# Attention and routed FFN on one core: rounding of the FFN's middle values moved from VectorE to ScalarE, ranks in another PSUM bank, slots later, per-chunk waits in the first down group, one gate pass

## The chip, the cores and the metric

The kernel is one program on one core of a Trainium2 chip. The metric is the device time of one execution in microseconds (us); less is better. PE is TensorE, PEld its weight load, DVE VectorE, ACT ScalarE, POOL GpSimd, SP the engine that issues most DMAs.

## The reference, cut to what matters

```python
x = x + attention(layernorm(x), ctx, ctx, mask, ...)       # 8 batches of 512 tokens, width 256, 16 heads, 64 keys
xf = layernorm(x).reshape(-1, 256)                          # 4096 tokens
top1 = argmax(softmax(xf @ gate_w.T))                       # 2 experts
h = relu(masked @ w1[e] + b1[e])                            # 256 -> 1024, for each expert; masked = xf where top1 == e, else 0
routed = sum over e of (h @ w2[e] + b2[e])                  # a token masked out of an expert still gets the constant relu(b1) @ w2 + b2
shared = relu(xf @ sw1 + sb1) @ sw2 + sb2                   # for all tokens
out = x + routed + shared
```

All data are float32. The kernel splits each operand of a large product in a rounded float32r part ("high") and the remainder ("low"), and adds three products: high by high, high by low, low by high.

## The kernel before, in words

**Attention stage.** A loop over the batches b. In it every engine works through a list of steps whose order is written out by hand in a function `attention(b, ...)` of its own, and engines meet at counting semaphores. The attention of batch b and the shared FFN of batch f = b - 1 are woven together, so that matmuls of the FFN (`up`, `down`) stand between the steps of the softmax. PE's order in a batch: transpose the FFN's input rows (`shared_in_T`, L1059), scores of tile 1, `up` 0, 1, 2, `probs_T` 0 (L1002), scores 2, `up` 3, `values` 0 (L1019), `probs_T` 1, scores 3, `up` 4, 5, `rank`, `values` 1, `probs_T` 2, `up` 6, `values` 2, `probs_T` 3, `up` 7, `values` 3, then `down` 0 (L1103), `z_T`, `down` 1, the next batch's query transposes, `project_out`, `project_q`, `down` 2, scores 0 of the next batch, `down` 3.

**Softmax of a 128-token tile.** DVE takes the minimum of the scores with a mask cap (L654, `v_min`) and the row maximum (L657), POOL subtracts it (L340), ACT takes the exponential (L462), PE transposes the probabilities, ACT copies them from PSUM (L469), PE multiplies by the values, DVE normalises (L662, L664, `v_zn`).

**FFN's middle values.** Each of eight `up` chunks (6 matmuls, L1081) leaves 128x512 values in a PSUM bank. ACT reads them with ReLU and bias into `hf` (two buffers, L488, `a_hf`); the bank is then free for a later chunk: the chunk after next in the attention stage (2 banks), the fourth after it in the routed stage (4 banks). DVE copies `hf` to the rounded `hh` (L733, `v_hh`) and subtracts into `hl` (L735, `v_hl`). A `down` group is 24 matmuls, three for each chunk, into one accumulator; the first group of a batch or tile waits at its start until seven chunks are split, and for the eighth before its last three matmuls.

**Routing.** DVE multiplies each row with the two gate vectors (L704, eight passes of 128x256 in a batch) and compares the two sums (`choose`, L710). PE counts ranks with six small matmuls (`rank`) into the first columns of PSUM bank 6 (`ranks`), which is also the bank of `values` 0 and 2. So `rank` stands after the first `normalise`, and `values` 2 waits for `slots` (`v_slot`, wait at L1013), in which DVE reads the ranks and makes the rows' places. POOL then scatters the batch's rows by indirect DMA into `sorted_rows` (L351).

**Tail and routed stage.** After the last batch its shared FFN runs alone, then a loop over nine tiles of the sorted rows, the last of half size. In each: eight `up`, the transposes of the next tile's rows, four `down` groups into four banks. SP loads the expert's weights and rows; ACT and DVE split the weights (L482, L744); POOL gathers the residual rows, adds the constants (L410) and scatters the results to the output (L417).

## Time and profile before

| | |
|---|---|
| time, three runs | 680.95, 681.43 (median), 686.31 us |
| span of the profiled execution | 679.5 us, 12226 instructions |
| lowest and median run less that span | 1.45 and 1.93 us |
| busy, share of the span | PE 91%, PEld 81%, DVE 81%, POOL 42%, ACT 36% |
| granted clock of TensorE, mean | 0.956 |
| chain that ended last | PE 58%, DVE 22%, issue 15% |

A total for the profiled execution itself isn't given beside its span; what lies around the span is taken from the runs as above. In the rows below, a time in square brackets is idle time of that engine before the instruction, with what ended it. "L733" is a line of the kernel. A window's row is its start and end, its length, then busy time and number of instructions of PE, PEld, DVE, ACT and POOL, the granted clock as a share of full speed, the DMA engines' busy share and GB/s.

### The profile page before, as it was taken

Reading aid. Unit: us, or ns where it says so; the run is one execution under the profiler, and the core shown is the slowest. Engines: PE = TensorE matmul, PEld = TensorE weight load, DVE = VectorE, ACT = ScalarE, POOL = GpSimd, SP = SyncE. Lnnn points to the kernel's source line nnn. Section 1 sums busy time; section 2 is a strip of 40 time slices with the busy share of each in tenths; the row PEclk is TensorE's granted clock in tenths of the full one; section 3 lists DMA queues with packets and bytes.
Section 4 is the critical chain, followed back from the end, with each engine's and each line's share of the span. In section 5 each row is a group of like instructions: output and inputs, shape, how many; then the busy total and the mean of one; then the engine's idle time right before and its main releaser. Section 6 shows DMA issues by size and latency. Waiting matters only on the chain.

```text
span 679.5 us, 12226 instructions
## 1 busy us (share of the span) xinstructions
PE 620.1 (91%) x4204; PEld 548.9 (81%) x4204; DVE 553.7 (81%) x1162; ACT 244.0 (36%) x341; POOL 282.6 (42%) x224
## 2 busy tenths in 40 slices
PE   5976889979999989989999999989999999999993
PEld 3775679869879879869979879778888888898793
DVE  4888997997999999997999995976768668768770
ACT  2352332352243252252243242245245235334430
POOL 3364244235136225225136132123675647557471
PEclk9997789998989989997999999999999999999997
DMA  7698100000000000000000000155542551552410
GB/s 248 245 234 196 63 14 20 31 0 31 31 0 31 31 0 31 31 0 31 31 0 31 31 1 32 40 187 218 193 170 101 197 199 56 204 186 98 165 43 13
DMA packets 25782, 58.85 MB, mean 87 GB/s; under 512 B 4704, under 2 KB 16992, under 8 KB 22944
## 3 DMA queue, kind: packets, MB, share of 16 engines
q1 hardware_dynamic: 19568, 44.77, 19.7%
q0 software_dynamic: 4896, 12.87, 5.5%
q10 hardware_dynamic: 1296, 0.93, 0.5%
q8 instruction: 12, 0.20, 0.1%
q14 instruction: 10, 0.08, 0.0%
HBM read 40.27 MB, written 17.60 MB: 85 GB/s over the span
## 4 chain that ended last, share of the span: by engine, by line
PE 58%; DVE 22%; issue 15%; ACT 1%; DMA 1%; DVEq 0%; POOLq 0%; SPq 0%
PE ps L1103 27%; PE ps L1081 10%; DVE hh L733 7%; PE ps L1019 5%; PE ps L1041 4%; DVE SC L654 4%; PE ps L969 3%; DVE Zn L704 3%; DVE hl L735 2%; PE ps L989 2%; PE ps L1002 2%; PE ps L1059 1%; PE ps L950 1%; PE ps L1028 1%; PE ps L1117 1%
## 5 line engine op out<-in xcount | busy, mean ns | idle before, releaser
L488 ACT ACTIVATE hf<-ps,b_cur 128x512 f32<-128x512 f32 (+1 forms) x136 | 91.7, 675 | 180.4 <-PE ps L1081 123.1
L340 POOL TENSOR_TENSOR SC<-SC,mx 128x1024 f32<-128x1024 f32 x32 | 63.2, 1975 | 203.1 <-DVE mx L657 203.1
L735 DVE TENSOR_TENSOR hl<-hf,hh 128x512 fp32r<-128x512 f32 (+1 forms) x136 | 129.0, 949 | 4.7
L1103 PE MATMUL ps<-odd_w2h,hh 128*128 128x256 f32 x384 | 110.3, 287 | 6.1 <-DVE hl L735 6.1
L1103 PE MATMUL ps<-odd_w2h,hl 128*128 128x256 f32 x384 | 107.9, 281 | 0.0
L1103 PE MATMUL ps<-odd_w2l,hh 128*128 128x256 f32 x384 | 107.8, 281 | 0.0
L733 DVE CAST hh<-hf 128x512 fp32r<-128x512 f32 (+1 forms) x136 | 73.5, 541 | 29.9 <-ACT hf L488 29.8
L1103 PEld LDWEIGHTS ps<-odd_w2h,hh 128*128 128x128 f32 x384 | 72.5, 189 | 8.5 <-issue 4.5
L1019 PEld LDWEIGHTS ps<-vcur,PT 128*128 128x128 f32 x512 | 65.3, 204 | 15.6 <-issue 12.0
L1019 PE MATMUL ps<-vcur,PT 128*128 128x34 f32 x512 | 66.5, 288 | 8.7 <-DVE slot_i L722 8.6
L1103 PEld LDWEIGHTS ps<-odd_w2l,hh 128*128 128x128 f32 x384 | 72.5, 189 | 0.3
L1103 PEld LDWEIGHTS ps<-odd_w2h,hl 128*128 128x128 f32 x384 | 72.4, 189 | 0.0
L1081 PE MATMUL ps<-x2h,odd_w1h 128*128 128x512 f32 x192 | 67.7, 435 | 0.8 <-ACT x2h L479 0.8
L1081 PE MATMUL ps<-x2h,odd_w1l 128*128 128x512 f32 x192 | 63.0, 410 | 0.0
L1081 PE MATMUL ps<-x2l,odd_w1h 128*128 128x512 f32 x192 | 62.2, 405 | 0.0
L469 ACT ACTIVATE PT<-ps 128x512 f32<-128x512 f32 x64 | 35.5, 596 | 41.1 <-PE ps L1002 41.1
L1081 PEld LDWEIGHTS ps<-x2h,odd_w1l 128*128 128x128 f32 x192 | 38.2, 199 | 9.5
L1081 PEld LDWEIGHTS ps<-x2l,odd_w1h 128*128 128x128 f32 x192 | 37.4, 195 | 9.9 <-DVE x2l L729 0.5
L1103 PE MATMUL ps<-even_w2h,hh 128*128 128x256 f32 x144 | 40.9, 284 | 4.0 <-DVE hl L735 2.7
L351 POOL DMA_INDIRECT sorted_rows<-row,slot_i x32 | 33.5, 1048 | 23.8 <-DVE slot_i L722 16.5
L462 ACT ACTIVATE SC<-SC 128x1024 f32<-128x1024 f32 x32 | 33.9, 1060 | 25.6 <-POOL SC L340 25.6
L1081 PEld LDWEIGHTS ps<-x2h,odd_w1h 128*128 128x128 f32 x192 | 34.9, 200 | 8.9 <-issue 1.3
(179 smaller groups left out, 1332.1 us busy)
## 6 DMA issues: line engine op xcount, KB each, us to landing
stage<-in_L_ffn_w_dram SPq DMA_DIRECT2D x18, 1024.0 KB, 5.8
sorted_rows<-fill SPq DMA_DIRECT2D x1, 4626.0 KB, 26.1
shared_region<-sorted_rows SPq DMA_DIRECT2D x9, 514.0 KB, 6.2
X<-in_x_dram SPq DMA_DIRECT2D x8, 512.0 KB, 3.8
resid<-X SPq DMA_DIRECT2D x8, 512.0 KB, 2.6
X<-in_L_ffn_w_dram SPq DMA_DIRECT2D x1, 2048.0 KB, 19.0
stage<-in_L_ffn_sw_dram SPq DMA_DIRECT2D x2, 1024.0 KB, 6.1
crow_cur<-crow SPq DMA_DIRECT2D x9, 128.0 KB, 2.0
```

Source lines behind the costliest of these rows:

```text
L340: g.tensor_tensor(sc, sc, mx[:, i % 2, :].unsqueeze(2).broadcast_to([P, H, KEYS]), ALU.subtract).then_inc(s["p_sub"], 1)
L351: g.indirect_dma_start(out=sorted_rows, out_offset=bass.IndirectOffsetOnAxis(ap=slot_i[:, j:j + 1], axis=0), in_=row[:, j, :], in_offset=N ...
L462: a.activation(SC[:, i % 2, :], SC[:, i % 2, :], ACT.Exp).then_inc(s["a_exp"], 1)
L469: a.activation(PT[:, 4 * hlf:4 * hlf + 4, :].rearrange("p a n -> p (a n)"), A[hlf], ACT.Copy).then_inc(s["a_PT"], 1)
L488: a.activation(hf[:, c % 2, 0:n], ps[:, up_bank(c, routed), 0:n], ACT.Relu, bias=b1_cur[:, c:c + 1]).then_inc(s["a_hf"], 1)
L654: v.tensor_tensor(sc, Sb.rearrange("p s (h k) -> p (s h) k", k=KEYS), cap[:, bass.ds(b * TB + i, 1), :].broadcast_to([P, H, KEYS]), ALU.mi ...
L733: v.tensor_copy(hh[:, c, 0:n], hf[:, c % 2, 0:n]).then_inc(s["v_hh"], 1)
L735: v.tensor_tensor(hl[:, c, 0:n], hf[:, c % 2, 0:n], hh[:, c, 0:n].bitcast(F32), ALU.subtract).then_inc(s["v_hl"], 1)
L1019: last = T.matmul(Zb[i % 2][:, ZW * r:ZW * r + ZW], PT[:, q, :], vcur[:, ZW * r:ZW * r + ZW], start=True, stop=True)
L1041: last = T.matmul(A[h][:, C * j:C * j + C], z[:, k, P * i:P * i + P], w[:, k, :], start=(n == 0), stop=(n == (1 if first else 3) * KC - 1))
L1081: last = T.matmul(ps[:, up_bank(c, routed), 0:width], at[kind][:, k, P * c:P * c + P], xx[:, k, 0:width], start=(n == 0), stop=(n == 3 * K ...
L1103: last = T.matmul(banks[d % len(banks)][:, 0:C], hid[:, c, P * d:P * d + P], at[kind][:, c, :], start=(n == 0), stop=(n == 3 * HC - 1))
```

## The change

- `hh` is written by ACT, with the same ReLU and bias read from the same PSUM bank as `hf`, directly after `hf`. DVE's copy is gone; it keeps the subtraction. The waits that free a bank are now on `a_hh`, that is on both reads.
- `ranks` lies in bank 2, one of the scores' banks. `rank` stands after `up` 6, and waits for the minimum of the fourth tile, which is the last read of the scores. `values` 2 has no wait for `slots`. The query transposes of the next batch, which write bank 2, wait for it instead.
- DVE's `slots` stands after the split of chunk 6, not of chunk 4.
- The first `down` group waits before each chunk's three matmuls for that chunk's split.
- The gate multiplies with the difference `gd` of the two gate vectors (one subtraction, made once), in four passes in place of eight, and compares with zero. In the tail it stands after `ffn_in_low`.

```diff
-        ranks = Zb[0][:, 0:TB + 1]
+        ranks = ps[:, 2, 0:TB + 1]
...
-                a.activation(hf[:, c % 2, 0:n], ps[:, up_bank(c, routed), 0:n], ACT.Relu, bias=b1_cur[:, c:c + 1]).then_inc(s["a_hf"], 1)
+                up_out = ps[:, up_bank(c, routed), 0:n]
+                a.activation(hf[:, c % 2, 0:n], up_out, ACT.Relu, bias=b1_cur[:, c:c + 1]).then_inc(s["a_hf"], 1)
+                a.activation(hh[:, c, 0:n], up_out, ACT.Relu, bias=b1_cur[:, c:c + 1]).then_inc(s["a_hh"], 1)
...
-            def gate(b, e):
+            def gate(b):
                 dve.wait_ge(s["v_row"], b * 4 + 4)
                 for i in range(TB):
-                    if e > 0:
-                        dve.wait_ge(s["v_gate"], b * 8 + i + 1)
-                    v.tensor_tensor_reduce(out=Zn[:, i, :], in0=row[:, i, 0:C], in1=gw_b[:, e, :], scale=1.0, scalar=0.0,
-                                           op0=ALU.mult, op1=ALU.add, accum_out=gsc[:, i, e:e + 1]).then_inc(s["v_gate"], 1)
+                    v.tensor_tensor_reduce(out=Zn[:, i, :], in0=row[:, i, 0:C], in1=gd[:], scale=1.0, scalar=0.0,
+                                           op0=ALU.mult, op1=ALU.add, accum_out=gsc[:, i:i + 1]).then_inc(s["v_gate"], 1)
...
             def hidden_split(f, c, n=S):
-                dve.wait_ge(s["a_hf"], f * 8 + c + 1)
-                v.tensor_copy(hh[:, c, 0:n], hf[:, c % 2, 0:n]).then_inc(s["v_hh"], 1)
-                dve.wait_ge(s["v_hh"], f * 8 + c + 1)
+                dve.wait_ge(s["a_hh"], f * 8 + c + 1)
                 v.tensor_tensor(hl[:, c, 0:n], hf[:, c % 2, 0:n], hh[:, c, 0:n].bitcast(F32), ALU.subtract).then_inc(s["v_hl"], 1)
...
                 if not first:
                     hidden_split(f, 0)
                     hidden_split(f, 1)
-                    gate(f, 0)
+                    gate(f)
                 masked_max(b, 2, first)
                 if not first:
                     hidden_split(f, 2)
-                    gate(f, 1)
                     choose(f)
...
                     hidden_split(f, 4)
-                    slots(f)
                     hidden_split(f, 5)
...
                     hidden_split(f, 6)
+                    slots(f)
                     normalise(b, 2)
...
+            v.tensor_tensor(gd[:], gw_b[:, 1, :], gw_b[:, 0, :], ALU.subtract).then_inc(s["v_gd"], 1)
...
-            gate(B - 1, 0)
             ffn_in_low(B - 1)
-            gate(B - 1, 1)
+            gate(B - 1)
             choose(B - 1)
...
                 if not first:
                     pe.wait_ge(s["v_min"], b * 4)
+                    if not isinstance(b, int) or b > 1:
+                        pe.wait_ge(s["v_slot"], b - 1)
...
-                if i == 2 and not first:
-                    pe.wait_ge(s["v_slot"], b)
...
-            def rank(f, normalised):
+            def rank(f, masked):
                 pe.wait_ge(s["v_sel"], f + 1)
-                pe.wait_ge(s["v_zn"], normalised)
+                pe.wait_ge(s["v_min"], masked)
...
                 if routed:
-                    pe.wait_ge(s["a_hf"], f * 8 + (c - 3))
+                    pe.wait_ge(s["a_hh"], f * 8 + (c - 3))
...
                 elif c >= 2:
-                    pe.wait_ge(s["a_hf"], f * 8 + c - 1)
+                    pe.wait_ge(s["a_hh"], f * 8 + c - 1)
...
             def down(f, d, at=odd_w, banks=U):
-                if d == 0:
-                    pe.wait_ge(s["v_hl"], f * 8 + 7)
...
                 for c in range(HC):
-                    if d == 0 and c == HC - 1:
-                        pe.wait_ge(s["v_hl"], f * 8 + 8)
+                    if d == 0:
+                        pe.wait_ge(s["v_hl"], f * 8 + c + 1)
...
                     up(f, 5)
-                    rank(f, b * 4 + 1)
                 values(b, 1, first)
                 probs_T(b, 2, first)
...
                     up(f, 6)
+                    rank(f, b * 4 + 4)
                 values(b, 2, first)
```

## Rows read from the trace of the kernel before

**Rows 1.** Windows, one per batch: length, busy us (count) of five engines, clock, DMA.

```profile
72.20:127.15 54.95, 52.21 (x355) 46.88 (x356) 48.02 (x114) 18.29 (x28) 18.23 (x14) 0.89 0.06 21
127.15:180.82 53.67, 50.15 (x357) 44.62 (x356) 47.77 (x115) 18.06 (x28) 18.44 (x14) 0.94 0.05 20
...
231.03:281.24 50.21, 48.06 (x357) 42.61 (x356) 47.31 (x115) 18.04 (x28) 18.45 (x14) 0.97 0.06 21
281.24:334.66 53.42, 49.98 (x357) 44.70 (x356) 47.54 (x114) 18.07 (x28) 18.46 (x14) 0.94 0.05 20
...
384.87:430.84 45.97, 43.50 (x325) 38.83 (x323) 37.29 (x86) 15.59 (x24) 12.66 (x9) 0.96 0.07 24
```

**Rows 2.** Timeline of PE in one batch: start, length, engine, line, operation, idle before.

```profile
248.63 0.17 PE L1050 MATMUL ps<-sel,tri 128*128 128x5 bf16 x1 [1.24 <-DVE Zn L664]
...
251.42 1.20 PE L1081 MATMUL ps<-x2h,odd_w1h 128*128 128x512 f32 x2
...
255.12 1.94 PE L1019 MATMUL ps<-vcur,PT 128*128 128x34 f32 x16 [0.80 <-DVE slot_i L722]
```

**Rows 3.** The chain of that batch: start, length, what.

```profile
257.98 1.40 PE ps L1081 x6
```

**Rows 4.** Stretches of that batch and of the 281.24 one, clock after POOL.

```profile
252.00:253.00 1.00, 1.00 (x4) 0.81 (x3) 0.97 (x2) 0.40 (x1) 0.99 (x1) 0.50 0.00 0
306.00:308.00 2.00, 2.00 (x12) 2.00 (x12) 1.97 (x7) 0.00 (x0) 1.68 (x2) 0.50 0.12 41
```

**Rows 5.** Waits of the whole trace: total, times, longest.

```profile
PE ps L1019 <- DVE slot_i L722: 8.6, 7, 2.1
```

**Rows 6.** Costliest groups of the page, DVE: busy, mean ns, idle before.

```profile
L735 DVE TENSOR_TENSOR hl<-hf,hh 128x512 fp32r<-128x512 f32 (+1 forms) x136 | 129.0, 949 | 4.7
...
L733 DVE CAST hh<-hf 128x512 fp32r<-128x512 f32 (+1 forms) x136 | 73.5, 541 | 29.9 <-ACT hf L488 29.8
```

**Rows 7.** Groups by line, DVE's gate.

```profile
L704 DVE CUSTOM_DVE_ANT_0 Zn<-row,gw_b 128x256 f32<-128x256 f32 x64 | 23.2, 416 | 0.0
```

**Rows 8.** Timelines of DVE in the batch of rows 2.

```profile
236.53 2.28 DVE L735 TENSOR_TENSOR hl<-hf,hh 128x512 fp32r<-128x512 f32 x1
...
239.17 0.69 DVE L735 TENSOR_TENSOR hl<-hf,hh 128x512 fp32r<-128x512 f32 x1
...
249.46 1.22 DVE L654 TENSOR_TENSOR SC<-ps,cap 128x1024 f32<-128x1024 f32 x1
```

**Rows 9.** Timeline of POOL, same batch.

```profile
236.24 2.02 POOL L340 TENSOR_TENSOR SC<-SC,mx 128x1024 f32<-128x1024 f32 x1 [2.00 <-DVE mx L657]
```

**Rows 10.** Timeline of ACT, same batch.

```profile
234.61 0.69 ACT L488 ACTIVATE hf<-ps,b_cur 128x512 f32<-128x512 f32 x1 [1.86 <-PE ps L1081]
235.19 1.05 ACT L462 ACTIVATE SC<-SC 128x1024 f32<-128x1024 f32 x1
```

**Rows 11.** Stretches of the tail and of the eight whole routed tiles.

```profile
430.84:459.58 28.74, 25.41 (x166) 22.22 (x167) 23.38 (x59) 11.53 (x14) 6.44 (x8) 1.00 0.39 133
459.58:655.55 195.97, 189.66 (x1220) 170.10 (x1219) 145.14 (x193) 80.79 (x96) 113.81 (x81) 1.00 0.44 157
```

**Rows 12.** PE: end of a tile without idle time, and a tile with.

```profile
482.96 0.64 PE L1081 MATMUL ps<-x2h,odd_w1h 128*128 128x512 f32 x2
...
570.38 0.38 PE L1103 MATMUL ps<-even_w2h,hh 128*128 128x256 f32 x1 [0.72 <-DVE hl L735]
```

**Rows 13.** PE at the shared tail's first down group.

```profile
447.14 0.39 PE L1103 MATMUL ps<-odd_w2h,hh 128*128 128x256 f32 x1 [2.50 <-DVE hl L735]
```

**Rows 14.** POOL at the tail: the gathered rows have landed.

```profile
452.86 0.19 POOL L398 COPY ids_even<-shared_region 128x4 int32<-128x4 int32 x1 [6.78 <-DMA shared_region<-sorted_rows]
```

**Rows 15.** Chain at the end: wait before the last tile's first down group.

```profile
661.31 1.31 issue
```

**Rows 16.** POOL's last scatters to the output.

```profile
661.92 0.99 POOL L417 DMA_INDIRECT out_dram<-Zn,ids_odd  x1 [0.30 <-issue]
...
669.88 0.97 POOL L417 DMA_INDIRECT out_dram<-shared_region,ids_even  x1 [1.80 <-DVE shared_region L917]
```

More of the change, by code:

```diff
@@ L126, in attention_and_routed_ffn @@
         gw_b = sb("gw_b", [P, E, C])
+        gd = sb("gd", [P, C])
         crow = sb("crow", [P, E, C])
@@ L156, in attention_and_routed_ffn @@
         rec = sb("rec", [P, 2, H])
-        gsc = sb("gsc", [P, TB, E])
+        gsc = sb("gsc", [P, TB])
         sel = sb("sel", [P, TB + 1], BF16)
@@ L177, in attention_and_routed_ffn @@
             p_ident p_dmask p_tabs p_fill p_vz p_kb p_xb p_sub p_rowid p_ids p_rgc p_sel0 p_wl
-            v_ctxT v_kT v_vb v_tok v_tokr v_cvec v_cap v_rb1 v_crow v_st1 v_mv1 v_rs1 v_xh v_min v_max v_x2l v_hh v_hl
+            v_ctxT v_kT v_vb v_tok v_tokr v_cvec v_gd v_cap v_rb1 v_crow v_st1 v_mv1 v_rs1 v_xh v_min v_max v_x2l v_hl
             v_rec v_zn v_y v_x1 v_st2 v_mv2 v_rs2 v_row v_gate v_sel v_sa v_sb v_slot v_rsum v_R v_exp
             v_expi v_w1l v_w2l
-            a_ctxT a_rbc a_wqo v_wqo v_xTl v_qTl v_ZTl a_xT a_qT a_exp a_PT a_ZT a_x2h a_hf a_w1h a_w2h
+            a_ctxT a_rbc a_wqo v_wqo v_xTl v_qTl v_ZTl a_xT a_qT a_exp a_PT a_ZT a_x2h a_hf a_hh a_w1h a_w2h
             t_ctx t_k t_v t_const t_T1 t_q t_s t_PT t_z t_ZT t_wo t_rank t_T2 t_up t_down""".split()
@@ L256, in routed_in @@
                 sp.dma_start(crow_cur[:], crow[:, bass.ds(e, 1), :].rearrange("p e c -> p (e c)")).then_inc(s["d_crow"], 16)
-                sp.wait_ge(s["a_hf"], t * 8 + 8 * B)
+                sp.wait_ge(s["a_hh"], t * 8 + 8 * B)
                 sp.dma_start(b1_cur[:], b1_c[:, bass.ds(e, 1), :].rearrange("p e j -> p (e j)")).then_inc(s["d_b1"], 16)
@@ L1092, in down @@
                     else:
-                        pe.wait_ge(s["a_hf"], f * 8 + 5 + d)
+                        pe.wait_ge(s["a_hh"], f * 8 + 5 + d)
                 elif d >= 2:
@@ L1096, in down @@
                 else:
-                    pe.wait_ge(s["a_hf"], f * 8 + 7 + d)
+                    pe.wait_ge(s["a_hh"], f * 8 + 7 + d)
                 n = 0
                 for c in range(HC):
-                    if d == 0 and c == HC - 1:
-                        pe.wait_ge(s["v_hl"], f * 8 + 8)
+                    if d == 0:
+                        pe.wait_ge(s["v_hl"], f * 8 + c + 1)
                     for hid, kind in ((hh, "2h"), (hh, "2l"), (hl, "2h")):
```

5 lines of the change are left out of this document (3 added, 2 removed).

## The prediction, made before the changed kernel was run

> **What bounds the kernel now.** I read four views in this order.
>
> First the windows, one for each batch of the attention stage, cut at the transposes of the FFN rows [rows 1]. Three batches last 50.21 us, two 53.4 to 53.7, the first 54.95; in the last, of 45.97, there is no next batch to prepare. PE and DVE are both busy for about 48 us of 50.21, so neither share says who leads.
>
> Second, PE's timeline inside a batch [rows 2]. It has two holes. `rank` stands idle for 1.24 us until DVE has normalised tile 0, and `values` 1 is queued behind it. `up` 6 starts at 251.42; at full clock it takes 1.40 [rows 3], so `values` 2 could start at 252.82, but starts at 255.12, after DVE's `slots`: 2.30 us. The waits show the second hole in all seven batches, up to 2.1 us of plain idle time [rows 5]. Part of the 2.30 is clock: from the first hole to the second the granted clock falls from full to 0.50, which is 1.2 in place of 2.4 GHz [rows 4]. In the batch from 281.24 it is still 0.50 at 306 to 308, 25 to 27 us into the batch [rows 4]; at that place the batch of rows 2 is back at full clock (its `up` 7 takes 1.40 at 257.98, rows 3). That is the 3.2 us by which the one exceeds the other.
>
> Third, why DVE is late. Of each chunk it makes two passes, a cast of 0.541 us and a subtraction of 0.949 in the mean [rows 6]. The subtraction alone takes 0.69, and 2.28 where POOL's subtraction of the row maximum runs [rows 8, 9]. The gate adds 64 passes of 0.416 [rows 7]. Slots and the fourth mask minimum (249.46, rows 8) stand behind all of that.
>
> Fourth, the routed stage: eight whole tiles in 195.97 us at full clock, 24.50 each [rows 11]. The first tile has no hole, and the next one's `up` begins at 482.96, after 23.38 us [rows 11, 12]; the others wait at their first `down` group for DVE's last splits (0.72 in rows 12).
>
> **The change, part by part.**
>
> *Holes of a batch.* `rank` now waits for the minimum of tile 3, behind `up` 6; `values` 1 follows `up` 5 directly: 1.24 us. `values` 2 doesn't wait for slots: 2.30 us, clock included. Together 3.54 a batch. This needs DVE to be early enough for the next thing that PE asks of it, the exponential of tile 3 for `probs_T` 3, which PE wants right after `values` 2: at 255.12 + 1.94 - 3.54 = 253.5 [rows 2]. Before the fourth minimum (249.46) DVE loses four casts and a gate pass: 4 x 0.54 + 4 x 0.416 = 3.8, so it is at 245.6. From there run minimum 1.22, maximum about the same, POOL 2.02 and ACT 1.05 [rows 8, 9, 10], 5.5 in all: 251.1. That leaves 2.4 us. The whole batch: DVE 47.31 less 8 x 0.541 and 4 x 0.416 is 41.3 us, PE 50.21 - 3.54 = 46.7. PE is the bound, with DVE 5 us below. Seven batches: 7 x 3.54 = 24.8 us.
>
> *The longer half-clock stretches.* Without the holes I expect no fall of the clock at this point: a batch with both holes has a mean clock of 0.97 [rows 1], and 3.4 us at half clock are 0.034 of 50.21, so its rest runs at full clock, mixtures of scores, transposes and values among it. The batches at 53.67, 53.42 and the first exceed 50.21 by 3.46, 3.21 and 4.74; of the last I count 3.4. Sum 10.1. Attention stage: 34.9 us.
>
> *ACT's second read.* A read lasts 0.69, and ACT's next instruction starts 0.58 after it [rows 10]. So `hf` and `hh` end 1.27 us after the matmuls of a chunk, and the bank must be free when the next `up` is through, 1.40 later. It fits by 0.13, less a semaphore's way. Where three or more `up` follow each other (in each batch and in the tail) I bound the wait at 0 to 0.1 us, about 20 times, and take 1.0 in all. In the routed stage four banks leave more room. ACT's load in a batch rises from 18.0 by 8 x 0.6 to 23 of 47 [rows 1]. Queued behind the longer reads are the exponentials and the copies of the probabilities, 0.6 to 1.2 late each; they have the 2.4 us above. The new `hh` doesn't wait for the subtraction, so `hf` of the chunk after next comes earlier.
>
> *Slots later.* POOL's scatter, SP's and POOL's indirect DMAs of it, and the overwriting of `row` at the batch's end wait for slots. Slots are one split later in the order, but the order is some 4 us ahead: they end about where they did. The query transposes that now wait for them come some 9 us later. Cost 0; if that cover were gone, the 0.5 us of the five small operations. The gate vectors' difference is one more operation of about 0.4 us at the start; taken as 0, 0.4 at most.
>
> *Per-chunk waits.* The eight waits of a group are satisfied one by one; the first matmul after a stall shows 0.38 [rows 12] where its group has 0.28, so 0 to 0.1 a group, 17 groups, taken as 0.
>
> *Tail.* The first shared `down` group stalls 2.50 us [rows 13]; the chunk waits remove that. What is late next: PE needs the first gathered rows for the transposes behind the second group, and these had landed only at 452.86 [rows 14], 5.7 us after that group began, about when two groups of 24 matmuls are through. They hang on the scatter, so on slots, which gain some 0.5 us from the gate. So 0.5 is won of 2.5 (bounds 0 and 2.5).
>
> *Routed stage.* On PE's side 195.97 - 8 x 23.38 = 8.9, and 1.3 before the last tile's first group [rows 15], 10.2 together. But POOL's chain of gathers and scatters doesn't depend on PE until its last two scatters. The one before them starts at 661.92 [rows 16]; with 0.99 each and 0.30 between, the last could start at 664.5 in place of 669.88: 5.4 us. I take 5.4, since no row shows POOL faster; 10.2 is the other bound.
>
> *Sum.* 34.9 - 1.0 + 0.5 + 5.4 = 39.8 us off the span of 679.5: 639.7. With 1.45 to 1.93 around it, and as 681.43 - 39.8, the median is **641.6 us**.
>
> **Two places where a page speaks.** The trace shows that a subtraction with both inputs in SBUF stands still beside POOL [rows 8, 9]; so the remaining half of the split keeps that cost, and only its victims move. The Trainium skill, "SBUF — State Buffer", section "Who interferes with whom", says the same as a rule: a DVE instruction with two SBUF inputs contends with a GpSimd instruction that reads SBUF. By that rule the one gate pass that stays is open to it too, which is rival 2 below. On the clock, the rows show only that it fell after 1.24 us of idle time and a stretch of values and transposes [rows 2, 4]. The Trainium skill, "TensorE: Matmul & The Clock Gate", section "Part 4: PE-mode transpose", says that transposes don't count as busy in the same way as matmuls. By that rule filling the hole may not be enough, which is rival 1.
>
> **The rivals.**
>
> 1. *The clock falls all the same* (0.20). `values` 1, `probs_T` 2, `values` 2 and `probs_T` 3 are small matmuls and transposes; they stay, with `up` 6 between. For it: in the batch from 281.24 the clock stayed low while such work ran [rows 4]. Against it: in the batch of rows 2 `up` 7 runs at full clock amid the same kinds of work, once there is no hole [rows 3]. Price: `up` 6 keeps its extra 1.1 us in seven batches, and the three long stretches stay: 7.7 + 10.1 = 17.8, so 659; half of it, 650.
>
> 2. *DVE and POOL stay the lead* (0.20). POOL's subtractions now meet other splits and the gate. Each hit costs 2.28 - 0.69 = 1.6 us [rows 8]; two more a batch than before use up the 2.4 us and leave a wait for the exponential of tile 3. If half of the 3.54 comes back: 7 x 1.8 = 12.4, so 654.
>
> 3. *ACT becomes the bound, slower* (0.03). Place: the matmuls of each `up`, which wait for a bank through both reads. It decides from 39.8 / 136 chunks = 0.29 us above PE's 1.40, that is from 1.69 us for a pair in place of 1.27. If the second read began only after the first was complete and took twice as long, the pair would need about 1.84, and 136 x 0.44 = 60 us come on top: 702. Against it: the rows show back-to-back reads at 0.58 [rows 10].
>
> 4. *Nothing moves* (0.02). The holes would have to be filled at once by another wait of the same length, so that the time stays near 681.
>
> **How the numbers follow.** The forecast has 0.55. Its own range is 633 (all of PE's gain in the routed stage, no cost for ACT) to 648. The range over all reaches up to the full price of rival 1: 633 to 661. Below it and above it I leave 2 in 10. A change of 1% is about what a measurement of this kernel can tell from none. Faster by over 1% are the forecast and rivals 1 and 2: 0.94, with 0.01 of it taken off for their ends; within 1%: 0.03; slower: 0.03.
>
> **What would show it.** In the new trace PE should have no idle time at `rank` and at `values` 2; the batches should be 46.5 to 47.5 us long, all alike, at a granted clock of 1.00. DVE should be busy for some 41 us in them. If rival 1 holds, batches of 48 and of 51 us at a clock of 0.94 to 0.97 stand beside each other. If rival 2 holds, PE idles before `probs_T` 3 or `values` 1 with DVE or POOL as releaser. If rival 3 holds, PE idles before `up` with ACT's `hh` as releaser. The routed tiles should take 23.4 us, and POOL's last scatters should follow each other without waiting for DVE; if instead they still wait, POOL has become faster too and the gain in this stage is above 5.4. The forecast is wrong as a whole if a batch still takes over 49 us.

## The result, and the profile after

| | before | after |
|---|---|---|
| median of 4 runs | 681.19 us (680.90 to 686.31) | 648.10 us (645.43 to 648.92) |
| span of the profiled execution | 679.5 us | 647.1 us |
| mean granted clock | 0.956 | 0.978 |

The ratio is 0.949, with a 95% interval of 0.946 to 0.953. The forecast was 641.6 us, with a range of 633 to 661. The direction and the account of the two holes held; what the forecast left out is a new wait that takes their place. The gain is 32.4 us of span where 39.8 were forecast, so 7.4 are missing: a new wait costs 9.2, the tail stands 2.4 worse than forecast, and the setup was 1.4 longer in this execution; a shorter batch (2.5) and a faster chain of POOL in the routed stage (3.1) give 5.6 back. That the median lies only 0.1 us above the 648 that the forecast gave itself is partly luck: without these 5.6 us it would be near 654.

First the windows, cut as in [rows 1] (start and end, length, busy time and count of PE, PEld, DVE, ACT, POOL, clock, DMA share, GB/s). The last row is the tail.

```profile
73.54:123.87 50.33, 49.24 (x354) 44.01 (x355) 43.94 (x99) 22.73 (x36) 19.21 (x14) 0.94 0.06 22
...
219.42:267.18 47.76, 46.68 (x356) 41.89 (x355) 42.65 (x99) 22.52 (x36) 19.38 (x14) 1.00 0.06 22
...
362.74:405.07 42.33, 41.59 (x324) 37.76 (x322) 31.39 (x70) 20.06 (x32) 13.27 (x9) 1.00 0.07 26
405.07:435.70 30.63, 27.12 (x166) 23.23 (x167) 17.66 (x43) 16.18 (x22) 7.24 (x8) 0.94 0.38 125
```

The five batches from 123.87 on are all alike, 47.76 to 47.78 us, at a granted clock of 1.00; before, they lay between 50.2 and 53.7. PE's timeline answers to [rows 2]: rank runs without a wait, and `values` 2 follows at once.

```profile
239.73 0.18 PE L1049 MATMUL ps<-sel,tri 128*128 128x5 bf16 x1
...
239.90 1.95 PE L1018 MATMUL ps<-vcur,PT 128*128 128x34 f32 x16
```

Both holes are gone. But a batch is 47.77 us long and PE busy for 46.7 of it. The waits of the trace (answering to [rows 5]) show a new one in their list, and PE's timeline shows its place, the query transposes of the next batch:

```profile
PE ps L951 <- DVE xh L628: 15.1, 7, 8.7
```

```profile
253.54 1.06 PE L951 MATMUL ps<-ident,xh 128*128 128x128 f32 x8 [1.04 <-DVE xh L628]
```

Of the 15.1 us, 8.7 are one wait in the setup, which the kernel before has as well; six batches have 1.04 to 1.08. `xh` is the normalised input of the next batch, four passes of DVE. Its timeline, then POOL's:

```profile
249.11 4.18 DVE L628 TENSOR_SCALAR xh<-X,mvA,rsA 128x256 f32 x4
```

```profile
248.59 0.96 POOL L352 DMA_INDIRECT sorted_rows<-row,slot_i  x1 [0.30 <-issue]
249.58 1.05 POOL L321 TENSOR_TENSOR kblk<-kT,dmask 128x512 f32<-128x512 f32 x1
250.76 0.61 POOL L329 CAST kbh<-kblk 128x512 fp32r<-128x512 f32 x1
251.45 1.27 POOL L331 TENSOR_TENSOR kbl<-kblk,kbh 128x512 fp32r<-128x512 f32 x1
252.67 0.48 POOL L336 COPY vcur<-vblk 128x272 f32 x1
```

The same in the kernel before, DVE and then POOL:

```profile
265.96 1.39 DVE L625 TENSOR_SCALAR xh<-X,mvA,rsA 128x256 f32 x4
```

```profile
261.33 1.04 POOL L320 TENSOR_TENSOR kblk<-kT,dmask 128x512 f32<-128x512 f32 x1 [0.39 <-PE ps L1019]
...
264.43 0.41 POOL L335 COPY vcur<-vblk 128x272 f32 x1
```

Read each time from the start of its own batch (231.03 before, 219.42 after). POOL's key building begins after 30.3 and after 30.2 us: it hasn't moved. `xh` begins after 34.9 and after 29.7. Before, the four passes ran when POOL was through and took 1.39 us; now they begin 0.5 us ahead of POOL's four operations, lie beside them, and take 4.18. The matmuls that want them are also earlier, so the delay reaches PE. POOL's building of keys (four operations, the first and last of which are shown for the kernel before) follows its scatters, and these follow `slots`. Before, it waited 0.39 us more for PE's last `values`. After, these end at 245.87, yet it begins at 249.58, right behind the scatters: `slots` hold it.

The tail (cut as in [rows 11]) takes 30.63 us in place of 28.74. The first shared `down` group has no wait (before, 2.50, [rows 13]); a wait of about the same length stands before the transposes of the gathered rows, and the clock falls behind it (windows of 2 us):

```profile
427.73 1.97 PE L1058 MATMUL ps<-ident,shared_region 128*128 128x128 f32 x8 [2.67 <-DMA shared_region<-sorted_rows]
```

```profile
428.00:430.00 2.00, 2.00 (x11) 2.00 (x11) 0.49 (x1) 0.86 (x2) 0.00 (x0) 0.50 0.95 368
```

From the start of the tail the transposes of the gathered rows begin after 22.66 us (before 22.17, without a wait), DVE's `slots` at 7.24 (before 7.29). So 0.5 us of the 1.9 are the later start, and the other 1.4 are the clock. The rows themselves are 0.7 us later than before by POOL's first copy of them (22.74 and 22.02), though `slots` are not. That lies in POOL's four scatters, which end 14.1 us into the tail and not 13.4: three of them begin while a subtraction of DVE runs and take 1.27, 1.45 and 1.33 us, the other 0.96.

In the routed stage every whole tile takes 23.46 us and PE has no idle time in them; from the first `up` to the end of the last scatter it is 202.8 us, before 211.3. POOL's last scatters (answering to [rows 16]) follow each other:

```profile
634.97 0.97 POOL L418 DMA_INDIRECT out_dram<-Zn,ids_odd  x1 [0.30 <-issue]
...
637.53 0.97 POOL L418 DMA_INDIRECT out_dram<-shared_region,ids_even  x1 [0.30 <-issue]
```

Two groups of the page, answering to [rows 6]; the cast has no row any more:

```profile
L734 DVE TENSOR_TENSOR hl<-hf,hh 128x512 fp32r<-128x512 f32 (+1 forms) x136 | 119.9, 890 | 77.5 <-ACT hh L491 77.5
...
L491 ACT ACTIVATE hh<-ps,b_cur 128x512 fp32r<-128x512 f32 (+1 forms) x136 | 91.9, 676 | 0.0
```

DVE stood idle for 34.6 us before its casts and subtractions ([rows 6]) and now for 77.5 before the subtractions alone: it waits for ACT. ACT's second read costs 92 us of ACT and nothing that PE sees but 4.1 us of weight loads in 11 waits, none over 0.4.

### The profile page after: what moved, and what is told of

It reads as the page before. It is cut to its first block, busy times and chain, and to the rows that moved or that the text cites. A ratio compares the mean times of both kernels' runs of the same rounds, so it can differ in the third digit from the quotient of the medians.

```text
span 647.1 us, 12180 instructions
## 1 busy us (share of the span) xinstructions
PE 605.2 (94%) x4204; PEld 537.5 (83%) x4204; DVE 485.2 (75%) x963; ACT 316.8 (49%) x477; POOL 293.1 (45%) x224
## 4 chain that ended last, share of the span: by engine, by line
PE 48%; issue 20%; POOL 11%; DVE 9%; DMA 8%; ACT 1%; POOLq 1%; SPq 0%; DVEq 0%
PE ps L1080 14%; PE ps L1100 7%; PE ps L1018 6%; PE ps L990 4%; PE ps L1003 4%; PE ps L1040 4%; POOL out_dram L418 4%; DVE xh L628 3%; PE ps L970 3%; POOL shared_region L405 3%; POOL Zn L405 3%; DMA out_dram<-shared_region,ids_even 2%; DMA X<-in_x_dram 2%; PE ps L1058 2%; PE ps L951 1%
## 5 line engine op out<-in xcount | busy, mean ns | idle before, releaser
L734 DVE TENSOR_TENSOR hl<-hf,hh 128x512 fp32r<-128x512 f32 (+1 forms) x136 | 119.9, 890 | 77.5 <-ACT hh L491 77.5
L341 POOL TENSOR_TENSOR SC<-SC,mx 128x1024 f32<-128x1024 f32 x32 | 68.5, 2140 | 177.2 <-DVE mx L660 177.2
L491 ACT ACTIVATE hh<-ps,b_cur 128x512 fp32r<-128x512 f32 (+1 forms) x136 | 91.9, 676 | 0.0
L1080 PE MATMUL ps<-x2h,odd_w1h 128*128 128x512 f32 x192 | 65.4, 422 | 0.8 <-ACT x2h L480 0.8
L1018 PEld LDWEIGHTS ps<-vcur,PT 128*128 128x128 f32 x512 | 61.4, 192 | 2.5 <-ACT PT L470 0.5
L1080 PE MATMUL ps<-x2h,odd_w1l 128*128 128x512 f32 x192 | 60.8, 398 | 0.0
L1018 PE MATMUL ps<-vcur,PT 128*128 128x34 f32 x512 | 60.6, 274 | 0.0
L1080 PE MATMUL ps<-x2l,odd_w1h 128*128 128x512 f32 x192 | 60.3, 395 | 0.0
L480 ACT ACTIVATE x2h<-ps 128x512 fp32r<-128x512 f32 x34 | 19.0, 617 | 62.0 <-PE ps L1058 62.0
L1080 PEld LDWEIGHTS ps<-x2h,odd_w1h 128*128 128x128 f32 x192 | 32.2, 190 | 12.1 <-ACT hh L491 4.1
```

What stands on the lines that cost most here:

```text
L341: g.tensor_tensor(sc, sc, mx[:, i % 2, :].unsqueeze(2).broadcast_to([P, H, KEYS]), ALU.subtract).then_inc(s["p_sub"], 1)
L491: a.activation(hh[:, c, 0:n], up_out, ACT.Relu, bias=b1_cur[:, c:c + 1]).then_inc(s["a_hh"], 1)
L734: v.tensor_tensor(hl[:, c, 0:n], hf[:, c % 2, 0:n], hh[:, c, 0:n].bitcast(F32), ALU.subtract).then_inc(s["v_hl"], 1)
L1018: last = T.matmul(Zb[i % 2][:, ZW * r:ZW * r + ZW], PT[:, q, :], vcur[:, ZW * r:ZW * r + ZW], start=True, stop=True)
L1080: last = T.matmul(ps[:, up_bank(c, routed), 0:width], at[kind][:, k, P * c:P * c + P], xx[:, k, 0:width], start=(n == 0), stop=(n == 3 * K ...
```

## The experiments

Twelve kernels ran. The kernel before had medians of 680.5, 681.4 and 686.3 us beside them, so ratios are compared, or spans against 679.5 (before) and 647.1 (after). A span is that of one execution. Executions of the kernel before range from 676 to 689 us, so a difference of some 5 us between two spans is no firmer than its ratio.

| kernel | median, us | ratio, 95% interval | span |
|---|---|---|---|
| before + `hh` by ACT alone | 660.55 | 0.971 (0.963 to 0.978) | 658.2 |
| before + ranks and slots alone | 675.91 | 0.993 (0.989 to 0.997) | 673.8 |
| before + one gate pass alone | 668.71 | 0.981 (0.974 to 0.989) | 670.3 |
| before + waits by chunk alone | 675.92 | 0.993 (0.988 to 0.997) | 674.6 |
| after without `hh` by ACT | 657.54 | 0.960 (0.952 to 0.967) | 654.8 |
| before + `hh` by ACT + ranks and slots | 653.57 | 0.953 (0.945 to 0.960) | 653.9 |
| after + POOL's order changed | 637.57 | 0.935 (0.930 to 0.939) | 635.1 |
| after + DVE's order changed | 637.84 | 0.934 (0.930 to 0.939) | 636.3 |
| after + tail's order changed | 644.32 | 0.944 (0.940 to 0.949) | 641.6 |
| DVE's order + tail's order | 635.71 | 0.932 (0.928 to 0.936) | 631.7 |
| POOL's order + tail's order | 635.56 | 0.928 (0.921 to 0.934) | 633.6 |
| after + a third read by ACT | 709.41 | 1.035 (1.027 to 1.043) | 707.5 |

**`hh` by ACT alone.**

```diff
+                a.activation(hh[:, c, 0:n], up_out, ACT.Relu, bias=b1_cur[:, c:c + 1]).then_inc(s["a_hh"], 1)
...
-                v.tensor_copy(hh[:, c, 0:n], hf[:, c % 2, 0:n]).then_inc(s["v_hh"], 1)
```

> The kernel before with one part of the change: ACT writes hh, DVE has no cast. Theory A (DVE's load ahead of rank and slots makes both holes): three casts of 0.54 us leave before rank (1.6 against a hole of 1.24) and five before slots (2.7 against 2.30), so both holes and the falls of the clock go by this part alone; routed tiles lose most of their wait too. 645 to 655 us, batches about 48. Rival B (the order of rank, slots and values is what costs, whatever DVE's load): holes stay, only the routed stage gains: 668 to 675.

Measured: 21.3 us of span. The hole at `rank` is gone in all batches. The second stays, at 1.22 us, and the batches are nearly all 48.2 us long:

```profile
195.22 1.94 PE L1019 MATMUL ps<-vcur,PT 128*128 128x34 f32 x16 [1.22 <-DVE slot_i L724]
```

```profile
271.11:319.32 48.21, 46.92 (x356) 41.84 (x355) 42.89 (x107) 22.52 (x36) 18.57 (x14) 1.00 0.06 22
```

A single hole of 1.22 us leaves the clock at 1.00 in five of the six batches from 124.93 on. So this part removes one hole, half of the other, and nearly all of the half-clock stretches. The time, 660.55, lies between the two expectations (645 to 655, and 668 to 675), and neither held as a whole. What keeps the second hole is in `slots` itself: the operation `slotB` of 128x4 begins while POOL's row maximum is subtracted and takes 1.79 us, where it takes 0.15 in the kernel before. That is 1.6 us, against a hole of 1.22.

```profile
193.02 1.79 DVE L720 TENSOR_TENSOR slotB<-sel,tok_r 128x4 f32<-128x4 bf16 x1
```

The passes of `xh` aren't stretched in any batch here: DVE with fewer casts comes earlier, but `slots` come earlier with it (21.8 us into the batch, not 23.8), and POOL's key building too.

```profile
304.05 1.38 DVE L627 TENSOR_SCALAR xh<-X,mvA,rsA 128x256 f32 x4
```

```profile
299.43 1.03 POOL L320 TENSOR_TENSOR kblk<-kT,dmask 128x512 f32<-128x512 f32 x1 [0.59 <-PE ps L1019]
```

**Ranks in the scores' bank, slots later, alone.**

```diff
-        ranks = Zb[0][:, 0:TB + 1]
+        ranks = ps[:, 2, 0:TB + 1]
...
-                if i == 2 and not first:
-                    pe.wait_ge(s["v_slot"], b)
```

> The kernel before with one part: ranks in bank 2, rank behind up 6, values 2 not waiting for slots, slots one split later. Theory A: DVE is no less busy, so the hole moves to probs_T 3, whose exponential comes about 1.5 to 2 us late; per batch 1.5 to 2 us are won, and some of the clock falls go: 662 to 672 us. Rival B: both holes go and nothing takes their place: 3.54 a batch and the clock, 645 to 650.

Measured: the span is 5.7 us shorter; the ratio of 0.993 is a small gain, and 675.9 lies above the 662 to 672 of the expectation. Both holes go, and one of 1.79 us opens at the next thing that PE asks of DVE, the exponential of tile 3:

```profile
149.60 1.09 PE L1004 MATMUL ps<-ident,SC 128*128 128x128 f32 x8 [1.79 <-ACT SC L462]
```

```profile
PE ps L1004 <- ACT SC L462: 11.7, 7, 1.8
```

Moving the waits alone moves the wait. This part pays once DVE is early. It is also the part that brings the collision: with all of DVE's casts and gate passes still there, the passes of `xh` take 2.8 to 3.4 us in all six batches that have them.

```profile
363.87 3.21 DVE L625 TENSOR_SCALAR xh<-X,mvA,rsA 128x256 f32 x4
```

```profile
365.14 1.05 POOL L320 TENSOR_TENSOR kblk<-kT,dmask 128x512 f32<-128x512 f32 x1
```

In the batch from 330.78 `slots` stand at 28.3 us, and only 4.8 us before `xh`; in the kernel before and with `hh` by ACT alone it is 11.1 or more. PE feels it in one batch (0.92 us), as the rest of the batch is late as well.

**One gate pass alone.**

```diff
-                    v.tensor_tensor_reduce(out=Zn[:, i, :], in0=row[:, i, 0:C], in1=gw_b[:, e, :], scale=1.0, scalar=0.0,
-                                           op0=ALU.mult, op1=ALU.add, accum_out=gsc[:, i, e:e + 1]).then_inc(s["v_gate"], 1)
+                    v.tensor_tensor_reduce(out=Zn[:, i, :], in0=row[:, i, 0:C], in1=gd[:], scale=1.0, scalar=0.0,
+                                           op0=ALU.mult, op1=ALU.add, accum_out=gsc[:, i:i + 1]).then_inc(s["v_gate"], 1)
```

> The kernel before with one part: one gate vector of differences, four passes a batch in place of eight. Theory A: 1.4 to 1.7 us of DVE time leave before slots and before the fourth mask minimum, so the second hole shrinks by as much: 7 x 1.5 and up to 7 us of clock, 664 to 672 us. Rival B: 681, no change.

Measured: 9.2 us of span, 11.8 by the medians, as expected in size but not in place. The expectation was that the second hole shrinks. Instead, four passes of 0.416 a batch close the hole at `rank`; that before `values` 2 stays, 1.93 to 1.96 us, and with it the clock falls in some batches:

```profile
249.53 1.94 PE L1018 MATMUL ps<-vcur,PT 128*128 128x34 f32 x16 [1.93 <-DVE slot_i L721]
```

```profile
175.03:226.93 51.90, 49.88 (x356) 44.80 (x355) 45.91 (x106) 18.08 (x28) 18.44 (x14) 0.93 0.05 20
226.93:275.64 48.71, 46.67 (x356) 41.81 (x355) 45.86 (x107) 17.95 (x28) 18.45 (x14) 1.00 0.06 22
```

Two neighbouring batches with the same hole: 3.2 us lie between them, and that is the clock.

**Waits by chunk alone.**

```diff
-                if d == 0:
-                    pe.wait_ge(s["v_hl"], f * 8 + 7)
...
-                    if d == 0 and c == HC - 1:
-                        pe.wait_ge(s["v_hl"], f * 8 + 8)
+                    if d == 0:
+                        pe.wait_ge(s["v_hl"], f * 8 + c + 1)
```

> The kernel before with one part: the first down group waits before each chunk. Both theories: nothing in the attention stage, routed tiles 23.4 to 23.7 us in place of 24.5, 1.3 at the last tile; the tail wins nothing, as PE then waits for the gathered rows. POOL's chain at the end allows 5.4 us plus what POOL itself gains. 672 to 677 us.

Measured: 4.9 us of span, and a ratio of 0.993, inside the expectation. The attention stage is as before. Every whole routed tile is 23.46 to 23.66 us from `up` to `up`, with DVE still making the casts:

```profile
497.47:520.93 23.46, 23.46 (x153) 21.24 (x152) 18.36 (x25) 10.44 (x13) 15.09 (x12) 1.00 0.46 168
```

So this part alone removes all idle time of PE in the tiles. With `hh` by ACT alone the tiles stay at 23.6 to 24.3.

**After without `hh` by ACT.** The first experiment's edit, undone in the kernel after.

> The changed kernel without ACT's second read: DVE casts hh as before; ranks, slots, chunk waits and the gate pass stay as changed. Theory A (each part takes load or order off one DVE chain, so the parts overlap and PE's own work is the floor): holes at rank and values 2 are gone by the order, DVE is 4.3 us busier in a batch, so a wait for the exponential of tile 3 stays, 0 to 1 us; batches 48 to 49, routed tiles 23.5. 655 to 662, that is 7 to 14 us worse than the changed kernel, less than the 20 that the same part won alone. Rival B (the parts are independent): 668.

Measured: 7.7 us of span longer than after. The part that is worth 21.3 us when it comes first is worth 7.7 when it comes last. The batches from the second on, the last apart, are 48.7 or 49.9 to 51.2. The wait for the exponential that was expected is there (0.30 us), but the one that counts is the new one, longer:

```profile
258.78 1.94 PE L951 MATMUL ps<-ident,xh 128*128 128x128 f32 x8 [2.79 <-DVE xh L626]
```

```profile
254.12 4.42 DVE L626 TENSOR_SCALAR xh<-X,mvA,rsA 128x256 f32 x4
```

**`hh` by ACT, ranks and slots.** The first two edits together, with the old gate and the old waits of `down`.

> The kernel before with ACT's second read and the rank and slots move, without chunk waits and with both gate passes. Theory A: DVE has enough slack by the casts alone for the new order, so the batches are nearly those of the changed kernel, 47.8 to 48.2, and the routed tiles stay at 24.1: 652 to 656. Rival B: 681 - 20 - 4.6 = 656 with batches that differ.

Measured: span 653.9. The exponential of tile 3 is late by 0.37 to 0.39 us in six batches; `xh` makes PE wait in only two (1.23 and 1.01), and the batches are 47.26 to 47.28 in the three from 220.96 to 362.77, shorter than with all four parts (47.76 to 47.78) and not alike, as was expected (two others take 48.5 and 49.9):

```profile
243.76 1.09 PE L1004 MATMUL ps<-ident,SC 128*128 128x128 f32 x8 [0.37 <-ACT SC L462]
```

With the second gate pass gone too (the waits by chunk don't touch a batch) this last 0.4 disappears. The collision is here already: `xh` takes 3.2 to 4.4 us in five of six batches. In the three short ones it takes 3.21 and is done 33.4 us into the batch, against 33.9 with all four parts, and PE, held up by 0.4 us ahead of it, doesn't wait for it.

**POOL's order.** In the kernel after, POOL adds the residual bias for the next batch before it builds that batch's keys.

```diff
             with pool.Fori(1, B - 1) as b:
                 attention(b, False)
+                residual_bias(b + 1)
                 keys_build(b + 1, False)
```

(`residual_bias` is gone from the start of `attention`, and one call for batch 1 stands ahead of the loop.)

> The changed kernel, with one edit on POOL: the residual bias of the next batch, which waits for xh, stands before the building of the next batch's keys, no longer after it. Theory A (xh is late for the query transposes because its four passes collide with POOL's key building: 4.18 us in place of 1.39): the passes take 1.4 us again, PE's 1.06 of idle time before the query transposes goes in six batches, batches of 46.7 us, 6.4 us off the changed kernel's 648: about 642. Rival C (xh is late since DVE gets to it late): passes start at the same time and PE still waits, 648.

Measured: 12.0 us of span off after, 9.2 of them in the attention stage; 1.3 are setup, and most of the rest is a tail in which the clock didn't fall. The residual bias has to wait for `xh`, so POOL now stands still while DVE makes it. The 642 expected was too high by the setup, the tail, and a batch of 46.26 us where 46.7 was taken. DVE, POOL, and a batch:

```profile
243.06 1.49 DVE L628 TENSOR_SCALAR xh<-X,mvA,rsA 128x256 f32 x4
```

```profile
244.76 2.38 POOL L313 TENSOR_TENSOR X<-X,bo_b 128x1024 f32 x1 [1.27 <-DVE xh L628]
247.10 1.04 POOL L321 TENSOR_TENSOR kblk<-kT,dmask 128x512 f32<-128x512 f32 x1
```

```profile
213.36:259.62 46.26, 46.26 (x357) 41.86 (x356) 40.01 (x99) 22.53 (x36) 19.26 (x14) 1.00 0.06 23
```

`xh` begins 29.70 us into the batch, as in the kernel after, takes 1.49 us, the wait of PE is gone, PE is busy for the whole of the batch. This shows the cause: the passes and their start were not changed, only what POOL does beside them.

**DVE's order.** The inverse root of the next batch's variance before split 7 and `normalise` 3.

```diff
+                    if not last:
+                        norm1_root(b + 1)
                     hidden_split(f, 7)
                     normalise(b, 3)
                     if not last:
-                        norm1_root(b + 1)
                         norm1(b + 1)
```

> The changed kernel, with one edit on DVE: the inverse root of the next batch's first norm stands before the split of chunk 7 and the last normalise, in time in which DVE idles 1.3 us. Theory A: xh then starts about 1.5 us earlier, ahead of POOL's key building, which waits for the last values; passes take 1.4 us, PE's wait of 1.06 goes: 642. A cost is possible: the split of chunk 7 and the last normalise end up to 1 us later, against a first down group that reaches chunk 7 about 2.5 us after its start. Rival C: the same 642, by the earlier start alone, with passes still slow.

Measured: again 46.26 a batch, 10.8 us off after. The passes were expected to escape POOL and to take 1.4 us. They still overlap it in part (2.79 us for the four from the second batch on), but start 1.4 us earlier and are ready before PE asks:

```profile
242.97 2.79 DVE L628 TENSOR_SCALAR xh<-X,mvA,rsA 128x256 f32 x4
```

**The tail's order.** In the tail DVE takes the gate and the choice before the low part of the FFN input and `slots` before the first two splits; PE counts ranks after `up` 0.

```diff
-            ffn_in_low(B - 1)
             gate(B - 1)
             choose(B - 1)
+            ffn_in_low(B - 1)
+            slots(B - 1)
             hidden_split(B - 1, 0)
             hidden_split(B - 1, 1)
-            slots(B - 1)
...
-                if c == 2:
+                if c == 0:
                     rank(f, B * TB)
```

> The changed kernel, with one edit in the shared tail: gate and choice right after the rows, before the low part of the FFN's input; rank behind up 0 and slots before the first split. Theory A (the tail waits for the gathered rows, and they for slots): slots end 2.5 us earlier, PE's 2.67 us before the transposes of the gathered rows goes, and with it the fall of the clock behind it (1.7): 3.5 to 4 us off, less 0.5 as up 0 waits longer for its low part: 644 to 645. Rival D (the rows' DMA is bound by the transfer of weights beside it): PE waits as before, 648.

Measured: the transposes of the gathered rows begin 20.12 us into the tail and not 22.66, PE doesn't wait, the clock stays up (the tail up to its transposes, then DVE's `slots`):

```profile
403.67:423.79 20.12, 19.19 (x111) 15.16 (x111) 11.71 (x38) 13.12 (x19) 7.01 (x8) 1.00 0.48 172
```

```profile
408.11 0.16 DVE L723 TENSOR_TENSOR slot_i<-slotA,slotB 128x4 int32<-128x4 f32 x1
```

The tail is 3.9 us shorter than after's: 2.5 from the earlier transposes, 1.4 from the clock. Together with a tail edit the two orders above give the best kernels of the study:

> Both edits of e6_root and e7_tail in the changed kernel. Theory A: the two gains add up, 6.4 + 3.5: 638. Rival E (POOL's chain of gathers and scatters sets the end): it starts when the residual rows are written, so it moves along; only if it didn't would the sum be less, 641 or more.

> The changed kernel with the edits of e5_pool_swap and e7_tail. The same two causes as e8_root_tail, the first cured on POOL's side: 634 to 636, the same as e8 within what can be told.

Their ratios are 0.932 and 0.928, with spans of 631.7 and 633.6. Their intervals overlap, so neither is shown to be the better; both beat before and after. In both, batches 2 to 6 take 46.26 to 46.28, and the transposes of the rows begin after 20.15 and 20.14 us.

**A third read by ACT.** `hh` is written twice, the second time after the first is complete, so that ACT's next chunk can begin 1.88 us after the last (1.14 in the kernel after), and the reads of one chunk end 1.99 us after they began (1.27).

```diff
+                a.activation(hh[:, c, 0:n], up_out, ACT.Relu, bias=b1_cur[:, c:c + 1]).then_inc(s["a_sp"], 1)
+                act.wait_ge(s["a_sp"], f * 8 + c + 1)
                 a.activation(hh[:, c, 0:n], up_out, ACT.Relu, bias=b1_cur[:, c:c + 1]).then_inc(s["a_hh"], 1)
```

> The changed kernel with ACT writing hh twice, the second time after the first is complete: one chunk costs ACT 0.58 + 0.69 + 0.69, about 2.0 us in place of 1.27, against 1.40 of PE. It measures the decision point of rival 3 of the prediction. Theory A: ACT becomes the bound of the up chunks: routed tiles about 3 us longer (26 to 27), batches 1.5 to 3 us longer, tail 3 to 4: 685 to 700, slower than the kernel before. Rival F (ACT still has room, as it is busy 49%): under 655.

Measured: 1.035 of before, 60.4 us of span more than after. The routed tiles go from 23.46 to between 26.6 and 29.7, and the batches from the second on, the last apart, to between 50.2 and 51.7. The expectation, 685 to 700, was too low. A tile, and what PE waits for in it:

```profile
497.35:525.39 28.04, 25.53 (x153) 22.89 (x152) 12.83 (x17) 19.45 (x29) 15.70 (x13) 0.94 0.41 145
```

```profile
PE ps L1102 <- DVE hl L736: 23.0, 14, 3.1
```

PE waits before its `down` groups for DVE's splits, and these stand behind ACT's reads; before `up`, the place that the prediction named for this case, it waits for `hh` in 14 places for 6.8 us. That the weight splits on ACT, busy for 19.5 of 28.0 us, are late as well is argued, not shown. For the change's ACT part this gives two points: with 1.27 us of reads for a chunk it costs nothing that shows, with 1.99 it undoes everything and more.

## Why the prediction was right or wrong

**Holes of a batch: right.** Neither `rank` nor `values` 2 waits in any batch, and the last batch, without a next one to prepare, takes 42.33 us where 45.97 - 3.54 = 42.4 was forecast.

**The longer half-clock stretches: right but for the first batch.** All batches from the second on have a granted clock of 1.00. Rival 1 (0.20) fell: with no hole before them, values and transposes don't bring the clock down. The rule weighed there (the Trainium skill, "TensorE: Matmul & The Clock Gate", section "Part 4: PE-mode transpose", by which transposes don't count as busy in the same way) isn't refuted by that, but in these batches it cost nothing. The first batch keeps 0.94; it still is 48.6 us long and at 0.95 in the kernel with POOL's order changed, where PE is busy throughout. So some 2.4 us of its clock come from what lies ahead of it, not from the holes. The prediction took 3.4 of its excess of 4.74 as gain, and 3.54 for its holes, 6.94 together; with POOL's order changed it is 6.3 shorter than before. The 0.6 that are missing are about what its first hole was short of: `rank` waited 0.57 us there (91.32), not 1.24.

**The step that failed is "Slots later", with its cost of 0, and with it "DVE to be early enough for the next thing that PE asks of it".** The latter named the exponential of tile 3, gave it 2.4 us, and stopped there. That thing was indeed in time: no wait at `probs_T` 3. The next one after it, `xh` for the query transposes, was not looked at. The prediction said of these transposes only that they come some 9 us after slots. Its working could have shown more: it had DVE gain 6 us a batch and PE 3.5, while POOL's scatters and key building hang on slots, which it held to "end about where they did". They did so (`slots` at 23.9 us into the batch, before 23.8), and for that reason POOL's key building stayed in place while DVE's passes moved 5.2 us forward onto it. The single parts bear this out. With `hh` by ACT alone DVE is earlier, `slots` and POOL move along, and `xh` takes 1.38 us in every batch; with ranks and slots moved alone DVE is no faster, and `xh` takes 2.8 to 3.4. The gate pass and the waits by chunk alone leave it at 1.38. So the collision comes with the later place of `slots` (in one part with that of `rank`; the two were not run apart), and the earlier PE makes it a wait. Price: the new wait with the issue behind it, 1.5 us in five batches and 1.7 in the first, 9.2 us together (331.53 us of attention stage, against 322.3 with POOL's order changed). Nor was the spot free before: the small operations of the inverse root stood there beside POOL, and the longest took 1.14 us (263.36) where they take 0.16 in the kernel after.

**The floor of a batch was sized 0.4 us too high** (46.7; measured 46.26 with PE fully busy). With the 42.33 of the last and the first batch's longer clock stretch, the stage without the new wait would be 322.3 us; the prediction had 358.66 - 34.9 + 1.0 = 324.8. The difference, 2.5, takes in the 1.0 for ACT's second read, which cost nothing that shows. DVE was forecast at 41.3 us of a batch; it was busy for 42.65, and for 40.0 where POOL doesn't stretch `xh`.

**Rival 2 (0.20) is half of what happened.** Its mechanism, a DVE pass stretched beside POOL, is the right one, and the price, 12.4 us, is near the 9.2. Its place was wrong: what reaches PE is not a subtraction or the gate against POOL's row maximum, but the normalisation against the key building. The subtractions even got shorter, 890 ns in the mean where they took 949. One operation did move onto the row maximum, the comparison `choose` of 128x4. It takes 1.87 us in each of the seven batches, where the kernel before took 0.16, and keeps DVE until POOL is through (its 2.28 us from 231.30 end at 233.58). PE doesn't feel it.

```profile
231.74 1.87 DVE L711 TENSOR_SCALAR sel<-gsc 128x4 bf16<-128x4 f32 x1
```

The Trainium skill, "SBUF — State Buffer", section "Who interferes with whom", was weighed for the gate pass; what it says of a `tensor_scalar`, that it can run in a mode that takes the port pair shared with GpSimd and then shuts the other out, is the line that bore on `xh`. By it a stretch beside POOL is to be expected, and the traces agree in what they show (1.39, 2.79, 4.18); that the passes ran in that mode no run shows.

**Rival 3 (0.03), ACT as the bound, fell.** A pair took 1.27 us as the rows of before said. The third read shows that there is a point from which ACT decides, between 1.27 and 1.99 us of reads for a chunk: at 1.99 the kernel is slower than before, 709 us. That the point is at 1.69 no run shows, and the prediction's way of pricing it, 136 x (1.99 - 1.40) = 80 us on top of 641.6, would give 722, too much.

**Tail: the right mechanism, the wrong sign.** What is late next was named rightly, the gathered rows. Forecast was 0.5 us of gain; measured are 1.9 of loss. The gate's 0.5 didn't reach `slots`: they stand behind the splits of chunks 0 and 1, which wait 0.71 and 0.70 for ACT's `hh`. And the hole, moved from before a `down` group to before eight transposes, let the clock fall to 0.50, 1.4 us. That fall is not certain: with 2.54 us of the same wait in the kernel with POOL's order changed, the clock stayed at 1.00. Reordering the tail recovers 3.9 us.

**Routed stage: 8.5 us where 5.4 were forecast.** Tiles of 23.46 for 23.38, and POOL's last scatters free of waits, as worked out. The bound "no row shows POOL faster" was where it went beyond: from its first gather to the last scatter of tile 7 POOL's own chain fell from 199.1 to 196.0 us. What got shorter in it are the gathers and the waits for their rows before the constants are added (42.7 to 38.4 us by the waits). Against that, the scatters to the output got longer, from 34.4 to 39.0. One kind of gather (POOL's groups by line, before and after):

```profile
L404 POOL DMA_INDIRECT Zn<-resid,ids_odd x16 | 29.3, 1832 | 7.3 <-POOL ids_odd L398 3.7 <-issue 3.7
```

```profile
L405 POOL DMA_INDIRECT Zn<-resid,ids_odd x16 | 26.7, 1668 | 7.3 <-issue 3.7 <-POOL ids_odd L399 3.6
```

Both kinds together go from 60.2 to 55.8 us. A gather's issue takes 1.0 us alone and 2.0 to 3.1 where it begins while DVE's weight split runs (below). That DVE's 72 casts fewer in this stage change how often the two meet is argued, not shown, and why the waits and the scatters changed is open; with the waits by chunk alone, casts and all, the two kinds took 59.0.

**The sum.** Attention: 27.1 for 33.9 (34.9 less ACT's 1.0). Tail: -1.9 for +0.5. Routed: 8.5 for 5.4. The setup took 1.4 us longer in the profiled execution (first transposes at 73.54 for 72.18; the twelve other kernels, with the same setup, range from 71.70 to 73.76), so it isn't the change's. 27.1 - 1.9 + 8.5 - 1.4 = 32.3, of 32.4 measured. The single parts, run one by one, give 21.3 + 5.7 + 9.2 + 4.9 = 41.1, 8.7 more than together. That is near the 9.2 of the new wait, which hardly shows in any of them, so this sum by itself doesn't show that they overlap. What shows it is the part by ACT, worth 21.3 us first and 7.7 last: the cast, the gate pass and the moved waits work on the same two holes.

## What to carry to other kernels

When one engine is sped up and its order is changed as well, list every meeting of it with the other engines, and ask what each of them hangs on. With the speed alone POOL moved along and the passes of `xh` met nothing. With `slots` one place later POOL stayed where they hold it, DVE's passes came 5 us earlier, and four that used to run alone tripled in length. A hole that is closed should be followed to the second and third thing that is asked for next, up to the end of the loop's round, not only to the next one. And where a loop's floor is known (PE's busy time at full clock), a batch that is longer by even 1.5 us is a wait that can be named, and here a change in the order of two calls removed it.

## What the runs showed of the hardware

- *A pass with one input from SBUF is held up by POOL as well.* `xh` is such a pass, 128x256 from SBUF to SBUF: four took 1.39 us alone, and 2.8 to 4.4 in the kernels in which they lie wholly or partly beside POOL's key building (4.18 in the kernel after, 2.79 with DVE's order changed).
- *Size doesn't matter for it.* The comparison of 128x4 took 1.87 us beside POOL's subtraction and 0.17 in the tail without it; with `hh` by ACT alone another operation of 128x4, `slotB`, took 1.79, and 0.15 elsewhere.
- *Not everything of POOL's holds DVE up.* In the tail of the kernel after a subtraction with two SBUF inputs took 0.69 us (419.07 and 420.69) while POOL filled two tiles with a constant (419.20 to 421.06).
- *POOL is stretched too, and who begins first matters.* Its subtraction of the row maximum took 2.02 us at 236.24 [rows 9], where DVE's subtraction began 0.29 behind it and took 2.28. In the kernel after it took 2.28 at 237.29, where DVE's had begun 0.16 ahead. In the kernel before, DVE's weight splits, with two SBUF inputs, run from 549.41 to 551.69 and from 552.25 to 554.53. The gather's issue begun at 549.21, ahead of the first, took 1.01 us; those begun inside them, at 550.52 and 552.87, took 2.04 and 2.54, and each ended 0.87 or 0.88 us after the split did.
- *A hole of 1.2 us alone didn't bring the clock down* in five of six batches (`hh` by ACT alone), one of 1.9 did in four of six (one gate pass alone), and from the second batch on none without a hole showed a fall. The length of the hole alone doesn't decide: before the tail's transposes the clock fell after 2.67 and after 2.00 us of idle time (the latter with `hh` by ACT and the moved ranks), and stayed up after 2.54 and 2.57.
